# The layernorm root moved from GpSimd to ScalarE and VectorE, with a new order of the first loads and of the work

**Profile.** One profiled execution on the slowest core, in us unless ns is written; L12 is line 12 of the kernel. 1 busy time (PEld: TensorE's weight loads), 2 busy tenths in 40 slices (PEclk: granted clock), 3 DMA queues, 4 the chain that ended last, 5 costly groups with the idle time before them and its releaser, 6 DMA issues.

```text
span 384.4 us, 5963 instructions; the slowest of 8 cores (380.9 to 384.9 us)
## 1 busy us (share of the span) xinstructions
PE 351.4 (91%) x2176; PEld 306.2 (80%) x2176; DVE 264.4 (69%) x500; ACT 188.6 (49%) x363; POOL 206.0 (54%) x158
## 2 busy tenths in 40 slices
PE   0675799879999999999999999999999999999996
PEld 0664687769898888879888989888888898788885
DVE  2466358966787587876786778767786768865652
ACT  1545424643554554663464346555446446555450
POOL 2465845573349533883466525963296247834630
PEclk9988999989999999999999999999999999999999
DMA  6940301122102301141102310160114011361101
GB/s 179 281 175 35 106 35 61 49 84 109 30 26 78 115 2 55 56 139 54 55 8 82 106 55 2 55 193 0 56 55 137 2 56 54 101 147 57 55 0 55
DMA packets 12540, 28.84 MB, mean 75 GB/s; under 512 B 1504, under 2 KB 1632, under 8 KB 12512
## 3 DMA queue, kind: packets, MB, share of 16 engines
q1 hardware_dynamic: 12512, 28.47, 23.7%
HBM read 27.94 MB, written 0.52 MB: 74 GB/s over the span
## 4 chain that ended last, share of the span: by engine, by line
PE 74%; DVE 13%; POOL 4%; ACT 4%; DMA 3%; issue 2%; ACTq 0%; DVEq 0%; POOLq 0%
PE ring L933 31%; PE attended L933 11%; PE summed_out L933 11%; PE scores L933 11%; PE ring L1015 8%; DVE crossed L787 3%; DVE prob L809 2%; DVE row_max L801 2%; ACT prob L670 2%; DVE rot L784 1%; DMA wo_raw<-in_xq 1%; DMA wv_raw<-in_wv 1%; DVE stats L862 1%; PE scores L1003 1%; DVE probT L815 1%
## 5 line engine op out<-in xcount | busy, mean ns | idle before, releaser
L670 ACT ACTIVATE prob<-scores,row_max 128x128 f32<-128x128 f32 (+3 forms) x64 | 47.3, 740 | 73.1 <-DVE row_max L801 72.9
L520 POOL TENSOR_TENSOR rot<-rot,crossed 128x512 f32<-128x512 f32 x31 | 40.0, 1290 | 51.4 <-DVE crossed L787 51.4
L933 PE MATMUL scores<-kT,qT 128*128 128x512 f32 (+3 forms) x288 | 64.4, 354 | 2.2 <-ACT prob L670 2.2
L815 DVE TENSOR_TENSOR probT<-ring,probT 128x512 fp32r<-128x512 f32 (+1 forms) x80 | 49.9, 634 | 22.9 <-ACT probT L599 22.1
L933 PE MATMUL attended<-probT,v 128*128 128x512 f32 (+3 forms) x288 | 63.1, 355 | 0.3 <-DVE probT L815 0.3
L599 ACT ACTIVATE probT<-ring 128x512 fp32r<-128x512 f32 (+1 forms) x80 | 44.0, 551 | 24.3 <-PE ring L1015 19.8
L503 POOL TENSOR_TENSOR wo_parts<-wo_raw,wo_parts 128x512 fp32r<-128x512 f32 x28 | 40.1, 1432 | 29.3 <-ACT wo_parts L599 29.3
L933 PEld LDWEIGHTS scores<-kT,qT 128*128 128x128 f32 x288 | 48.2, 191 | 8.5 <-ACT prob L670 2.2
L933 PE MATMUL ring<-xnT,wk_parts 128*128 128x512 f32 x192 | 49.6, 409 | 4.2 <-DVE xnT L752 4.2
L503 POOL TENSOR_TENSOR wq_parts<-wq_raw,wq_parts 128x1024 fp32r<-128x1024 f32 x16 | 38.7, 2420 | 26.1 <-ACT wq_parts L599 26.1
L801 DVE TENSOR_REDUCE row_max<-scores 128x1 f32<-128x128 f32 (+3 forms) x64 | 47.0, 752 | 6.7 <-PE scores L1003 6.0
(11 more groups left out here) (98 smaller groups left out, 423.9 us busy)
## 6 DMA issues: line engine op xcount, KB each, us to landing
wq_raw<-in_wq SPq DMA_DIRECT2D x15, 512.0 KB, 3.5
wo_raw<-in_wo SPq DMA_DIRECT2D x28, 256.0 KB, 2.7
prob<-in_x SPq DMA_DIRECT2D x4, 512.0 KB, 11.3
wk_raw<-in_wk SPq DMA_DIRECT2D x8, 256.0 KB, 3.0
wv_raw<-in_wv SPq DMA_DIRECT2D x4, 512.0 KB, 3.4
cos_sin<-in_tables SPq DMA_DIRECT2D x2, 512.0 KB, 12.8
wq_raw<-in_wbase SPq DMA_DIRECT2D x2, 512.0 KB, 5.9
wq_raw<-in_wo SPq DMA_DIRECT2D x2, 512.0 KB, 3.5
```

What stands on the lines that cost most here:

```text
L520: pool.tensor_tensor(rot[:, u % ROT, :], rot[:, u % ROT, :], crossed_row(u), ALU.add).then_inc(rotated, 1)
L670: act.activation(prob_row(t), score_row(t), ACT.Exp, bias=row_max[:, t:t + 1], accum_out=row_sum[:, t:t + 1]).then_inc(exp_done, 1)
L815: dve.tensor_tensor(probT[:, c % PARTS, LO, 0:n], bank("pt", c)[:, 0:n], probT[:, c % PARTS, HI, 0:n].bitcast(f32), ALU.subtract)\
L933: mm = pe.matmul(to, lhs[a], rhs[b], start=first and n == 0, stop=last and n == 2)
```

**Timings so far.**

| what | value |
|---|---|
| time, median of 3 runs | 388.32 us (386.15 to 388.8) |
| profiled execution, its own time | 387.32 us |
| span of its slowest core (core 2) | 384.9 us (other cores 380.9 to 384.4) |
| busy in that span: PE, DVE, POOL, ACT | 351.4, 264.4, 206.0, 188.6 us |
| mean granted TensorE clock, all cores | 0.987 to 0.991 |
| PE busy from 0 to 10 us | 0.00 us |
| PE busy from 80 to 120 us | 37.50 of 40 us |
| PE busy from 120 to 340 us | 217.22 of 220 us |
| PE busy from 340 to 385 us | 41.13 of 45 us |

**Reference program.**

```python
# x: (2, 1024, 512); 32 query heads, 8 key/value groups, head size 128
def _layernorm(x, axis=-1, eps=1e-05):
    m = jnp.mean(x, axis=axis, keepdims=True)
    v = jnp.var(x, axis=axis, keepdims=True)
    return (x - m) / jnp.sqrt(v + eps)
...
q = _rope(hidden_states @ Wq + bq); k = _rope(hidden_states @ Wk + bk); v = hidden_states @ Wv + bv
scores = q k^T / sqrt(128), causal; probs = softmax(scores); ctx = probs v
attention = ctx @ Wo + bo
...
ffn = x @ W_base.T + b_base + gated sum of 8 experts of rank 16
return x + attention(_layernorm(x)) + ffn(_layernorm(x))
```

**Modification.** The root of the variance was eight small instructions on GpSimd, among them a power. Now ScalarE takes the logarithm and an exponential of minus one half of it, and VectorE does one step of refinement and the product with the mean in five instructions. The load of the first 256 key rows (`load_x(0)`) is issued ahead of the first query weights (`load_wq(0)`). Nearly all `_AT` tables have new numbers: in those for the jobs ahead of group 0, projection Q23 comes straight after Q01 and ahead of the transposes of tiles 2 to 5, and K1 and both V units come before group 0 instead of K1 and the second V unit inside it; those for the groups 0 to 7 are shifted by some steps as well. The sizes and number of the matrix products do not change. The declarations of the new semaphores are left out of the diff.

```diff
@@ -57,74 +57,75 @@
-SCORE_AT = (0, 0, 2, 3, 6, 9, 14, 17)
+SCORE_AT = (0, 0, 2, 3, 6, 8, 14, 18)
 PROJ_AT = (2, 7, 12, 17)
-V_AT = (6, 16)
-TURN_AT = (13, 14, 16, 19, 22, 23, 25, 26, 30, 30)
-ATTEND_AT = (18, 18, 18, 25, 25, 27, 30, 30, 32, 35)
+V_AT = (5, 16)
+TURN_AT = (13, 14, 16, 21, 22, 24, 24, 26, 30, 30)
+ATTEND_AT = (19, 19, 19, 25, 25, 27, 30, 30, 31, 32)
 OUT_AT = (36, 39, 42, 42)
-MAX_AT = (0, 1, 2, 2, 7, 11, 14, 17)
-NORM_AT = (3, 6, 6, 6, 10, 15, 16, 19)
-CROSS_AT = (2, 10, 14, 17)
+MAX_AT = (1, 1, 2, 2, 7, 11, 14, 18)
+NORM_AT = (3, 3, 6, 7, 9, 15, 15, 19)
+CROSS_AT = (2, 10, 14, 18)
 V_LOW_AT = (6, 18)
-P_LOW_AT = (14, 14, 16, 21, 22, 23, 25, 28, 32, 33)
-CTX_LOW_AT = (21, 35)
-
-EXP_AT = (3, 3, 3, 3, 7, 10, 16, 17)
-V_HIGH_AT = (4, 16)
-P_HIGH_AT = (14, 14, 16, 19, 21, 22, 22, 27, 30, 33)
-CTX_HIGH_AT = (18, 33)
-ROT_HIGH_AT = (9, 12, 15, 20)
-WO_HIGH_AT = (17, 21, 37, 40)
-WQ_HIGH_AT = (6, 14)
-WK_HIGH_AT = (16,)
-WV_HIGH_AT = (16,)
-
-ROTATE_AT = (0, 6, 8, 18)
-ROT_LOW_AT = (3, 8, 14, 22)
-WO_LOW_AT = (18, 18, 34, 40)
-WQ_LOW_AT = (1, 15)
-WK_LOW_AT = (18,)
-WV_LOW_AT = (16,)
-
-LOAD_WQ_AT = (3, 12)
+P_LOW_AT = (14, 14, 15, 21, 24, 24, 25, 28, 32, 33)
+CTX_LOW_AT = (22, 35)
+
+EXP_AT = (3, 3, 3, 3, 7, 10, 15, 18)
+V_HIGH_AT = (4, 15)
+P_HIGH_AT = (14, 14, 16, 19, 21, 23, 23, 27, 30, 32)
+CTX_HIGH_AT = (19, 32)
+ROT_HIGH_AT = (9, 14, 16, 25)
+WO_HIGH_AT = (18, 21, 38, 40)
+WQ_HIGH_AT = (6, 13)
+WK_HIGH_AT = (21,)
+WV_HIGH_AT = (17,)
+
+ROTATE_AT = (1, 5, 10, 22)
+ROT_LOW_AT = (2, 10, 13, 23)
+WO_LOW_AT = (20, 23, 36, 36)
+WQ_LOW_AT = (1, 9)
+WK_LOW_AT = (22,)
+WV_LOW_AT = (17,)
+
+LOAD_WQ_AT = (2, 8)
 LOAD_WK_AT = (13,)
-LOAD_WV_AT = (21,)
-LOAD_WO_AT = (13, 22, 25, 28)
-
-
-X_TURN_AT = (2, 2, 6, 9, 11, 12, 14, 15, 24, 24)
-FIRST_PROJ_AT = (4, 12, 13, 26)
-FIRST_V_AT = (18, 26)
-STATS_AT = (0, 0, 3, 4, 4, 4, 5, 6, 7, 7)
-MOMENTS_AT = (0, 4, 12)
-X_LOW_AT = (0, 0, 8, 8, 8, 8, 16, 19, 22, 22)
-FIRST_CROSS_AT = (7, 13, 13, 24)
-FIRST_V_LOW_AT = (24, 29)
-X_NORM_AT = (1, 2, 4, 7, 8, 9, 14, 15, 19, 19)
-X_HIGH_AT = (3, 3, 7, 9, 10, 11, 18, 18, 22, 22)
-FIRST_HIGH_AT = (0, 3, 3, 9, 14, 26)
-FIRST_ROT_HIGH_AT = (11, 18, 18, 26)
-FIRST_V_HIGH_AT = (20, 26)
-ROOT_AT = (0, 5, 10)
-FIRST_LOW_AT = (2, 5, 6, 15, 19, 22)
-FIRST_ROTATE_AT = (8, 16, 17, 23)
-FIRST_ROT_LOW_AT = (12, 18, 18, 23)
-
-
-GATE_AT = (2, 6)
-BASE_AT = (12, 13)
-GTURN_AT = 17
-MOE_AT = (19, 20)
-GATE_COPY_AT = (3, 7)
-GATE_MAX_AT = 10
+LOAD_WV_AT = (15,)
+LOAD_WO_AT = (15, 26, 26, 33)
+
+
+X_TURN_AT = (2, 2, 9, 9, 9, 9, 13, 13, 13, 16)
+FIRST_PROJ_AT = (4, 5, 10, 17)
+FIRST_V_AT = (16, 18)
+STATS_AT = (0, 0, 2, 2, 3, 4, 7, 7, 10, 10)
+X_LOW_AT = (3, 3, 10, 10, 10, 11, 13, 14, 14, 17)
+FIRST_CROSS_AT = (6, 11, 12, 17)
+FIRST_V_LOW_AT = (22, 22)
+X_NORM_AT = (1, 1, 5, 5, 7, 7, 12, 13, 13, 13)
+X_HIGH_AT = (2, 2, 10, 10, 10, 10, 14, 14, 14, 17)
+FIRST_HIGH_AT = (0, 2, 3, 10, 15, 23)
+FIRST_ROT_HIGH_AT = (10, 14, 16, 26)
+FIRST_V_HIGH_AT = (17, 17)
+VARIANCE_AT = (1, 5, 12)
+FIRST_ROOT_AT = (0, 5, 11)
+ROOT_AT = (1, 5, 12)
+FIRST_LOW_AT = (2, 3, 6, 9, 15, 20)
+FIRST_ROTATE_AT = (7, 13, 13, 17)
+FIRST_ROT_LOW_AT = (12, 13, 13, 18)
+
+
+GATE_AT = (2, 5)
+BASE_AT = (10, 13)
+GTURN_AT = 18
+MOE_AT = (23, 23)
+GATE_COPY_AT = (5, 9)
+GATE_MAX_AT = 11
 GATE_EXP_AT = 9
-GATING_AT = 11
-GATED_AT = 16
-LAST_WQ_AT = (11, 23)
-RESIDUAL_AT = 22
-LAST_OUT_AT = (40, 45)
+GATING_AT = 13
+GATED_AT = 15
+LAST_WQ_AT = (12, 23)
+RESIDUAL_AT = 16
+LAST_OUT_AT = (47, 47)
 def due(g, s, at):
@@ -238,10 +239,10 @@
         row_inv = sb("row_inv", [P, ST])
         stats = sb("stats", [P, XT, 6])
         moments = sb("moments", [P, XT, 2])
-        rstd = sb("rstd", [P, 6, XT])
-        minus_half = sb("minus_half", [P, XT])
+        rstd = sb("rstd", [P, 5, XT])
         gate = sb("gate", [P, 4, QT, E])
         thr = sb("thr", [P, 10, QT])
+        eps = sb("eps", [P, 1])
         bthr_wide = sb("bthr_wide", [P, 2])
         consts = rot[:, ROT - 1, 0:2 * P]
...
@@ -451,8 +454,8 @@
             sp.dma_start(wo_raw[:, :, :], rows(xq)).then_inc(x_in[0], 16)
             sp.dma_start(consts, masks[:, P:3 * P]).then_inc(const_in, 16)
+            load_x(0)
             load_wq(0)
-            load_x(0)
             load_x(1)
             load_wk(0)
             load_wq(1)
@@ -526,39 +529,10 @@
                                    rotated_part(u, HI).bitcast(f32), ALU.subtract)\
                     .then_inc(rot_lo, 1)
-            steps = 0
-
-            def step(instruction):
-                nonlocal steps
-                steps += 1
-                instruction.then_inc(root_step, 1)
-                pool.wait_ge(root_step, steps)
-
-            def root(n):
-
-
-                of = STAGES[n]
-                pool.wait_ge(moments_ready, n + 1)
-                step(pool.tensor_scalar(rstd[:, 0, of], moments[:, of, 1], EPS, None, ALU.add))
-                step(pool.tensor_tensor(rstd[:, 1, of], rstd[:, 0, of], minus_half[:, of],
-                                        ALU.pow))
-                step(pool.tensor_tensor(rstd[:, 2, of], rstd[:, 1, of], rstd[:, 1, of], ALU.mult))
-                step(pool.tensor_tensor(rstd[:, 3, of], rstd[:, 2, of], rstd[:, 0, of], ALU.mult))
-                step(pool.tensor_scalar(rstd[:, 2, of], rstd[:, 3, of], -0.5, 1.5, ALU.mult,
-                                        ALU.add))
-                step(pool.tensor_tensor(rstd[:, 4, of], rstd[:, 2, of], rstd[:, 1, of], ALU.mult))
-                step(pool.tensor_tensor(rstd[:, 5, of], moments[:, of, 0], rstd[:, 4, of],
-                                        ALU.mult))
-                pool.tensor_scalar(rstd[:, 3, of], rstd[:, 5, of], -1.0, None, ALU.mult)\
-                    .then_inc(rstd_ready, 1)
-
+            pool.memset(eps[:, :], EPS).then_inc(eps_ready, 1)
             first_low = {"q": low_q, "k": low_k, "v": low_v}
-            pool.memset(minus_half[:, :], -0.5).then_inc(half_ok, 1)
-            pool.wait_ge(half_ok, 1)
             for g in range(-1, GROUPS + 1):
                 for s in range(STEPS):
-                    for n in first(g, s, ROOT_AT):
-                        root(n)
                     for n in first(g, s, FIRST_ROTATE_AT) + of_next(g, s, ROTATE_AT):
                         rotate(n)
                     for n in first(g, s, FIRST_ROT_LOW_AT) + of_next(g, s, ROT_LOW_AT):
@@ -635,6 +609,16 @@
                     act.wait_ge(proj_done, proj_count(0, Q23))
                 copy(wo_parts[:, n % 2, HI, :], wo_raw[:, n % 2, :]).then_inc(wo_hi, 1)
+            def first_root(n):
+                of = STAGES[n]
+                act.wait_ge(eps_ready, 1)
+                act.wait_ge(var_ready, n + 1)
+                act.activation(rstd[:, 0, of], moments[:, of, 1], ACT.Ln, bias=eps[:, :])\
+                    .then_inc(log_ready, 1)
+                act.wait_ge(log_ready, n + 1)
+                act.activation(rstd[:, 1, of], rstd[:, 0, of], ACT.Exp, scale=-0.5)\
+                    .then_inc(root_ready, 1)
+
             def x_norm(t):
                 stage = next(n for n, of in enumerate(STAGES) if t < of.stop)
                 act.wait_ge(rstd_ready, stage + 1)
@@ -690,6 +674,8 @@
             first_high = {"q": high_q, "k": high_k, "v": high_v}
             for g in range(-1, GROUPS + 1):
                 for s in range(STEPS):
+                    for n in first(g, s, FIRST_ROOT_AT):
+                        first_root(n)
                     for t in first(g, s, X_NORM_AT):
                         x_norm(t)
                     for t in first(g, s, X_HIGH_AT):
@@ -861,19 +847,37 @@
                     dve.wait_ge(x_in[t // 2], 16)
                 dve.bn_stats(stats[:, t, :], x_row(t)).then_inc(stats_ready, 1)
-            def first_moments(n):
+            steps = 0
+
+            def step(instruction):
+                nonlocal steps
+                steps += 1
+                instruction.then_inc(root_step, 1)
+                dve.wait_ge(root_step, steps)
+
+            def variances(n):
                 of = STAGES[n]
                 dve.wait_ge(stats_ready, of.stop)
                 for t in range(of.start, of.stop):
                     last = dve.bn_aggr(moments[:, t, :], stats[:, t, :])
-                last.then_inc(moments_ready, 1)
+                last.then_inc(var_ready, 1)
+
+            def root(n):
+
+
+                of = STAGES[n]
+                dve.wait_ge(root_ready, n + 1)
+                step(dve.tensor_tensor(rstd[:, 2, of], rstd[:, 1, of], rstd[:, 1, of], ALU.mult))
+                step(dve.scalar_tensor_tensor(rstd[:, 3, of], moments[:, of, 1], EPS,
+                                              rstd[:, 2, of], ALU.add, ALU.mult))
+                step(dve.tensor_scalar(rstd[:, 2, of], rstd[:, 3, of], -0.5, 1.5, ALU.mult,
+                                       ALU.add))
+                step(dve.tensor_tensor(rstd[:, 4, of], rstd[:, 2, of], rstd[:, 1, of], ALU.mult))
```

(18 more changed lines are left out.)

**Effect.** The edit cost 0.75% of the run time.

The changed kernel takes 391.0 us in the median against 387.67 us before: a ratio of 1.0075, with a 95% interval of 1.0051 to 1.0099. It is slower by 0.75%, where 383.2 us was forecast. The profiled execution took 390.15 us, with a span of 388.2 us on its slowest core, core 2, the same core as before.

A forecast was written before the change was run, and what follows sets the result against it. The prediction took TensorE to bound the groups (busy 217.22 of 220 us), so gains lay at the start: 0.3 + 3.4 + 2.5 - 1.0 = 5.2 us, all carried to the end. It forecast 383.2 us, between 378.5 and 388.5 us.

The forecast's parts named there:

- the groups' new tables: New steps inside the groups: counted as zero, plus or minus 2 us.
- the start's gain: Ahead of group 0 and in its first steps: 5.2 us in sum, all carried to the end.
- The 0.3 us for the first normalisation: First stage: normalisation starts near 10.5 instead of 10.8 us, after the first query weights land at 9.5 us; 0.3 us.
- K0's 3.4 us: Ahead of group 0: with Q23 straight after Q01, K0 starts near 28.7 instead of 32.1 us; 3.4 us.
- The third stage's root: Ahead of group 0: this root is done long ahead, closing perhaps 2.5 us more of the gaps from 30 to 40 us.
- 1 us given back in group 0: Group 0's first scores lose K1 and a V unit as filling: 1 us given back.
- The root itself: First stage: root estimated at 1.6 us instead of 2.9 us, 1.3 us less, of which 0.3 us counted as won.
- the weights' copy between root and normalisation: First stage: ScalarE copies the first query weights between root and normalisation, so little of the root's 1.3 us is won.
- The rival named for a slower kernel: Eight groups: TensorE waits about 1 us more in each for VectorE's low parts, ending at 391 us; slower by over 1%: 0.09.
- the sum of 5.2 us: Whole forecast gain, all from the start: 0.3 + 3.4 + 2.5 - 1.0 us.

**Why the prediction was wrong.**

**The main cause.** The changed kernel came out 0.75% slower because its new table for the Wo loads puts one of them behind the three loads of the residual in the last group. It took 10.24 us to land, ScalarE waited 5.06 us for it with the exponentials behind it, TensorE stood still for 4.55 us at 335 to 339 us, and the granted clock was 0.55 in the 5 us after. With those three loads issued three steps later, and nothing else touched, the changed kernel took 381.62 us, a ratio of 0.9863 (0.9844 to 0.9882) to the kernel before, in place of 391.0 us and 1.0075. The old kernel with that table alone took 392.31 us, a ratio of 1.0128. With only the two broadcast loads (256 KB each) moved the changed kernel took 382.05 us (ratio 0.9871), with only the 512 KB of input rows moved 389.11 us (1.006): the broadcasts hold the queue. The cores of one execution of the changed kernel agree: core 3 waited 2.4 us for the load and took 55.2 us for the last group, core 4 waited 6.1 us and took 59.2 us. The Trainium skill says ("DMA: Bandwidth & Descriptors", section "Queues, rings and completion order") that each DMA engine takes the descriptors of one queue's ring in the order in which they stand there. The traces agree: the Wo load landed at 336.0 us, 1 us after the second broadcast (325.31 us and 9.7 us), so 10.24 us after its issue, against 2.4 to 4.9 us for the Wo loads around there with the residual's loads moved.

**The step that failed.** The prediction took the groups' new tables as worth zero, plus or minus 2 us, and summed only the start. It read the tables as a slight shift of jobs that are there in each group alike. One of them crossed a job that exists in the last group only: step 22 of a group lies ahead of the next group's step 0, step 26 lies behind it, and the last group's step 0 is where the residual is loaded. That could be read from the diff and the program of the loads before any run; the prediction looked at the order of issues for the first loads alone. With it failed the step that the start's gain is all carried to the end: on core 2 a lead of 5.4 us at the last group became a loss of 3.3 us.

**The start's gain, forecast as 5.2 us: too high.** K0 was forecast at 28.7 us and started at 28.95 us, 3.15 us sooner than before where 3.4 us was counted, so Q23 straight after Q01 worked as counted. The other terms missed. The 0.3 us for the first normalisation was counted beside K0's 3.4 us, though a gain ahead of K0 is already in K0's start. That normalisation was forecast at 10.5 us, 0.3 us sooner; it started at 11.54 us, 0.8 us later, because the first query weights landed at 10.56 us instead of the forecast 9.5 us and ScalarE copies them first. The third stage's root was forecast to be done long ahead and to close 2.5 us of the gaps from 30 to 40 us, less 1 us given back in group 0; VectorE had that root behind the rotation of Q23 in its order, so the chain went on to the variance at 31.75 us and the normalisation started at 33.92 us, against 35.46 us before. From 30 to 40 us TensorE was idle 3.74 us, against 4.15 us before, so 0.4 us of gaps was closed there and not 2.5 us. The granted clock was 0.69 in that stretch and 0.79 from 40 to 50 us, after TensorE's weight loads had stood idle 3.63 us ahead of K0; before, the low stretch was 20 to 30 us, at 0.66. K0's twelve products fell into it and took 4.17 us, where they had taken 2.96 us before. At group 1's first scores the lead on core 2 was 3.15 us, no more than at K0, where 1.5 us more was forecast.

**The root itself, forecast as 0.3 us at the start.** It took 1.5 us instead of 2.9 us, as estimated (1.6). Alone in the old order it changed the time by a ratio of 0.999 (0.9974 to 1.0006). That it would be worth little was right. At group 1 its gain was 1.1 us by the median of the eight cores (84.3 against 85.4 us). The reason given, the weights' copy between root and normalisation, held only in the new order, since alone the normalisation came 1.24 us sooner (9.52 against 10.76 us).

**The groups, forecast as zero.** On core 2 the lead grew from 3.15 us at group 1 to 5.37 us at group 7, 2.2 us. The order of the groups is worth more than that: with the residual's loads moved the stretch from group 2 to group 7 took 202.6 us (core 1), against 206.8 us before (core 2), 4.3 us less, and in the changed kernel part of it was lost on core 2 at a clock of 0.93 (310 to 320 us) and 0.81 (325 to 330 us) with TensorE busy without a break. In the old kernel TensorE waits twice between 120 and 330 us for the normalised probabilities, 1.5 us in sum; with the residual's loads moved the new order has no wait in that stretch, and from group 2 on its groups follow each other every 40.5 us on its slowest core, where the old ones alternate between 40.6 and 41.9 us. Which of the new steps does this was not tried.

**The rival named for a slower kernel** was a wait of 1 us in each of eight groups, ending at 391 us. The time agrees, the mechanism does not: the groups ahead of the last became faster, and one single hole of 4.55 us with its low clock cost it. Without that hole the kernel is 5.4 us faster than before (387.06 - 381.62), close to the sum of 5.2 us. That agreement is luck. In the traces of the two slowest cores it is made up of a lead of 3.0 us at the first scores of group 2 (128.08 - 125.05), 4.3 us won from there to group 7 and 2.1 us lost in the last group (52.1 against 50.0 us), while the sum had 5.2 us at the start and nothing for the rest. What the last group loses even so was not found.

**What to carry to other kernels.**

When a table of steps is shifted, look for the jobs that exist in one iteration only, the loads of the epilogue above all, and write down what stands ahead of what in each queue there: a load that moves behind them inherits their time. The broadcast rows here were small in bytes (256 KB) and long in the queue; loads like them are worth trying behind every load that an in-order engine will wait for, where, as here, their own consumer is far away. And a lead taken at the start is to be checked at each milestone down to the end: on core 2 a lead of 5.4 us at the last group was followed by a loss of 8.7 us inside it.

**What the runs showed of the hardware.**

The second stage's root on VectorE has an instruction of 4 columns that took 1.83 us, where the one behind it took 0.16 us, beside a subtraction on GpSimd, from the timeline of the changed kernel:

```profile
16.90 2.37 POOL L506 TENSOR_TENSOR wo_parts<-wv_raw,wo_parts 128x1024 fp32r<-128x1024 f32 x1
...
17.46 1.83 DVE L870 TENSOR_TENSOR rstd<-rstd 128x4 f32<-128x4 f32 x1 [0.66 <-ACT rstd L619]
...
19.32 0.16 DVE L871 SCALAR_TENSOR_TENSOR rstd<-moments,rstd 128x4 f32<-128x4 f32 x1
```

It ended at 19.29 us, as GpSimd's ended at 19.27 us. With the new root alone put into the old kernel it showed twice: 1.20 us in the second stage (GpSimd's subtraction ended at 18.41 us, the held instruction at 18.43 us) and, in the third, 2.23 us (30.72 to 32.95 us) beside a GpSimd subtraction of 2.37 us that had begun at 30.56 us. So a chain of tiny VectorE instructions was not cheap here while GpSimd ran a long one. The Trainium skill has this as a rule ("SBUF — State Buffer", section "Who interferes with whom"): a VectorE instruction with two inputs in SBUF contends with a GpSimd instruction that reads SBUF. The traces agree: the instructions that were held read both their operands from SBUF, and a similar one took 0.16 us once GpSimd was done.

The broadcast loads were slower than their size tells. In the changed kernel the input rows ahead of them (512 KB) landed at 329.0 us, the two broadcasts of 256 KB at 331.5 and 335.0 us, and the Wo load behind them, also 256 KB, at 336.0 us. So the broadcasts landed 2.5 and 3.5 us after what stood ahead of each, and the Wo load 1.0 us after. The busy tenths of the 16 DMA engines and the rate, in 40 slices of 0.45 us from 324 us on:

```profile
DMA  0000299899408999379697969999920000000000
GB/s 0 0 0 0 64 291 273 273 364 196 27 0 73 77 91 87 14 96 123 50 82 68 82 214 405 401 446 419 401 82 9 9 0 0 0 0 0 0 0 0
```

By the landing times the input rows are the stretch of 273 to 364 GB/s, the broadcasts the one from 329.4 to 334.4 us at 123 GB/s and less, with the engines 0.6 to 0.9 busy in all slices but one, and the Wo load is in the one of 401 to 446 GB/s. Moving the input rows away did not help the broadcasts: the first then landed 6.2 us after its issue, the second 9.6 us, against 6.7 and 9.7 us. Why they are slow stays open.
